# A graph-network kernel: moving dot products, a check and a clearing step inside its preparation

## The chip, the cores and the metric

The kernel runs on one core of a Trainium2 chip. The metric is the device time of one execution in microseconds (us). Engines are named as in the profile: PE is the matrix engine, DVE the vector engine, ACT the scalar engine, POOL the general-purpose engine that also issues the indirect gathers, SP the engine that issues most transfers. PE's clock has two levels, 1.2 and 2.4 GHz; the profile gives the granted share of the higher one.

## The reference

The input is a graph of 6250 nodes with 64 features each and 206250 edges, sorted by destination (`dst`). Each edge has 64 attributes. Four graph layers follow one another, each with a residual and a layer norm. The first one weights its edges, and only it matters here in detail:

```
pa  = sigmoid(edge_attr @ ps_w.T)            # one weight per edge: a dot product of 64 terms
h   = segment_sum(pa * (x * cj)[src], dst)   # sum over the edges of a node
x   = layernorm(x + h * ci)
```

The other three layers sum unweighted rows: a two-step mean aggregation, one with both edge directions, and a plain sum followed by two matrix products. The kernel does these with a dense matrix of edge counts (how many edges run from node a to node b), which it builds once.

## The kernel before

Nodes are cut into 50 blocks of 125. The kernel has three parts.

**Preparation** (to about 131 us). The kernel must find where each block's edges begin in the sorted list. It counts by sampling, then gathers short stretches of the list around each boundary ("low" and then "windows", tile EW) and counts again on DVE (lines 528 to 536). The result `below5` goes to DRAM (`all_dram`, SP line 1159) and comes back in another shape (tile ST, line 1161). From ST, DVE makes the index tables (lines 538 to 562); `V["index"]` marks the moment at which POOL may gather the first keys (`slots_of(0)`: KS from `src`, and PW, the edge weights, from `pa_dram`). A second copy of the starts, `below`, goes to DRAM as `wst_dram` (lines 1168 and 1169) and comes back shifted by one (tile nxt, line 1172); lines 564 to 568 compare the two, which is one part of an overflow verdict kept in `over`.

For the first two blocks the edge weights also have to be ready. `dot(1, 1)` and `dot(0, 1)` multiply the attributes (tile ea) with ps_w and reduce them to pac, for the odd and the even block of a pair; ACT takes the sigmoid; SP's `store_pa(0)` writes the odd block's weights to `pa_dram`, from where POOL gathers PW. Each dot counts up `dot_ready`; at 2, SP may load the attributes of the next pair into ea (`load_attr(1, 1)` and `load_attr(1, 0)`).

Before the build, DVE clears pad columns and pad rows of the tile pairs (lines 570 to 574). `V["slots"]` marks it, and ACT waits for it before it writes counts there.

**The build** (to about 1411 us): 25 turns, two blocks each, the first and the last written out and 23 in a loop. In a turn, `make_keys` (on DVE) turns gathered keys into two numbers per edge, PE transposes them (`turn_keys`), ACT copies them (`keys_kept`), DVE spreads them (tile kl, line 689) and makes one-hot rows in 25 groups g (KOH, LOH, and KWH with weights). PE multiplies these into counts (`windows`), ACT writes the counts into pairs, PE turns them, SP stores both forms. Group 3 also computes the next odd block's dots (`dot_of(1, i + 1)`), group 15 the next keys, group 20 the next even block's dots. POOL gathers the next turn's rows (tile G, 30 gathers) and keys; `rows_of` waits until PE has used the old rows.

**The passes** (from 1444 us): five sweeps over the stored counts, bound to what SP loads and PE multiplies. They begin once the verdict is known: DVE sums `over` and the degrees into total (lines 735 to 741), PE adds over partitions, DVE compares, and every engine reads the result.

Each engine runs its own instruction list in order, and waits by semaphores; so the order of the lines in a function is the order of the work on its engine.

Of the kernel before, what the change touches and what calls it, by code (L numbers as in the profile page):

```python
# [7 lines left out]
F32 = mybir.dt.float32  # L8
# [4 lines left out]
ALU = mybir.AluOpType  # L13
ACT = mybir.ActivationFunctionType
AX = mybir.AxisListType.X

P = 128
N, E, D = 6250, 206250, 64
BN = 125
# [3 lines left out]
WGRP = -(-NB * WB // P)  # L23
WT = 2
WE = WT * P
# [21 lines left out]
PITCH = P  # L47
# [77 lines left out]
def build(nc, x_t, cj_t, ci_t, src, dst, samples, edge_attr, ps_w, w1, b1, w2, b2, w3, w3o, b3s, b3i, b3o,  # L125
# [16 lines left out]
    with ExitStack() as ctx:  # L142
        def sb(name, shape, dt, c=ctx):
            return c.enter_context(nc.sbuf_tensor(name, shape, dt))

        def sem(name):
            return ctx.enter_context(nc.semaphore(name))
# [28 lines left out]
        below = sb("below", [P, TCOLS], F32)  # L176
# [3 lines left out]
        nxt = sb("nxt", [P, TCOLS], F32)  # L180
# [6 lines left out]
        over = sb("over", [P, 9], F32)  # L187
# [23 lines left out]
        pac = sb("pac", [P, BT], F32)  # L211
# [36 lines left out]
        pairs = sb("pairs", [P, 4, NB * PITCH // 2], BF16)  # L248
        slots = pairs[:, :, :].bitcast(FP8)
        with ExitStack() as lay0:  # L250
# [4 lines left out]
            ea = sb("ea", [P, BT, D], F32, lay0)  # L255
# [32 lines left out]
        spans = [slice(0, GT), slice(GT, BT)]  # L288
# [11 lines left out]
        dve_step = sem("dve_step")  # L300
        settled_waits = sem("settled_waits")
        y_stored, bst_stored = sem("y_stored"), sem("bst_stored")
        order_in, wst_stored, next_in = sem("order_in"), sem("wst_stored"), sem("next_in")
# [13 lines left out]
        zero_stored, pa_stored = sem("zero_stored"), sem("pa_stored")  # L317
# [37 lines left out]
        V = {}  # L355
# [33 lines left out]
        def settled(e):  # L389

            e.sem_inc(settled_waits, 1)

        def need(e, s, v):

            if not isinstance(v, int) or v > 0:
                e.wait_ge(s, v)
# [4 lines left out]
        def _(e):  # L401
            st = Count(dve_step)

            def step(ins, wait=True):
                v = st(ins)
                if wait:
                    e.wait_ge(dve_step, v)
                return v
# [102 lines left out]
            dotr = Count(dot_ready)  # L511

            def dot(b, have):

                e.wait_ge(ea_in[b], 16 * have)
                half = (AT if b else GT) // 2
                for t in (spans[b].start, spans[b].start + half):
                    ins = e.tensor_tensor(ea[:, t:t + half, :], ea[:, t:t + half, :],
                                          psw[:, :].unsqueeze(1).to_broadcast([P, half, D]), ALU.mult)
                    v = step(ins, False)  # L520
                e.wait_ge(dve_step, v)

            dot(1, 1)
            dotr(e.tensor_reduce(pac[:, spans[1]], ea[:, spans[1], :], AX, ALU.add))
            dot(0, 1)
            dotr(e.tensor_reduce(pac[:, spans[0]], ea[:, spans[0], :], AX, ALU.add))

            e.wait_ge(win_in, 16 * WGRP)
            step(e.tensor_copy(T3[:, :, :], WD))
            step(e.tensor_tensor(T3[:, :, :], T3[:, :, :], thr[:, 0:WGRP].unsqueeze(2).to_broadcast([P, WGRP, WE]), ALU.subtract))  # L530
# [1 line left out]
            for c in range(1, WN):  # L532
                step(e.tensor_scalar(T2, T3[:, :, :], c - 0.5, None, ALU.is_lt))
                step(e.tensor_reduce(nxt[:, 0:WGRP], T2, AX, ALU.add))
                step(e.tensor_tensor(below5[:, :, c], nxt[:, 0:WGRP], below[:, 0:WGRP], ALU.add))
            V["all"] = st.now

            e.wait_ge(all_in, 16)
            odds = ST[:, :].rearrange("p (t c) -> p t c", c=2)
# [21 lines left out]
                step(e.tensor_scalar(RC[:, :].rearrange("p (i b) -> p i b", b=2)[:, :, b], table[0:BN, 4 + b, :], 1.0, None, ALU.max))  # L561
            step(e.reciprocal(RC[:, :], RC[:, :]), False)

            e.wait_ge(next_in, 16)
            step(e.tensor_tensor(nxt[:, 0:WGRP], nxt[:, 0:WGRP], below[:, 0:WGRP], ALU.subtract), False)
            e.wait_ge(dve_step, st.now)
            step(e.tensor_scalar(nxt[:, 0:WGRP], nxt[:, 0:WGRP], float(WE), 0.0, ALU.subtract, ALU.max))
            step(e.tensor_reduce(over[:, 2:3], nxt[:, 0:WGRP], AX, ALU.add), False)

            e.wait_ge(zero_stored, 16)  # L570
            pad = pairs[:, 0:2, :].rearrange("p b (h c) -> p (b h) c", c=PITCH // 2)[:, :, BN // 2:PITCH // 2]
            step(e.memset(pad, 0.0), False)
            step(e.memset(pairs[96:P, 2:4, :].bitcast(F32), 0.0))
            V["slots"] = st.now

            ohr, owr = Count(oh_ready), Count(ow_ready)
            mvr, x3r = Count(mv_ready), Count(x3_ready)
# [34 lines left out]
            def dot_of(b, k):  # L612

                e.wait_ge(ea_in[b], 16 * (k + 1))
                if b == 1:
                    e.wait_ge(pa_stored, 16 * k)
                half = (AT if b else GT) // 2
                for t in (spans[b].start, spans[b].start + half):
                    ins = e.tensor_tensor(ea[:, t:t + half, :], ea[:, t:t + half, :],  # L619
                                          psw[:, :].unsqueeze(1).to_broadcast([P, half, D]), ALU.mult)  # L620
                    step(ins, t > spans[b].start)
                dotr(e.tensor_reduce(pac[:, spans[b]], ea[:, spans[b], :], AX, ALU.add))
# [25 lines left out]
            def one_hot(to, g, n, col, width):  # L648


                full = [P, n, width // 2, 2]
                s0 = slot_of(g)
                twos = iota_key[:, 0:width].rearrange("p (c s) -> p c s", s=2).unsqueeze(1).to_broadcast(full)
                want = kl[:, col * BN + OG * g:col * BN + OG * g + n, :].unsqueeze(2).to_broadcast(full)
                return e.tensor_tensor(to[:, s0:s0 + n, :].rearrange("p t (c s) -> p t c s", s=2), twos, want, ALU.is_equal)  # L655

            def weighted(g, n):

                t0, t1 = max(FT, OG * g), OG * g + n
                s0 = slot_of(g) + t0 - OG * g  # L660
                full = [P, t1 - t0, K2 // 2, 2]
                hot = KOH[:, s0:s0 + t1 - t0, :].rearrange("p t (c s) -> p t c s", s=2)
                for c in range(2):
                    w = ph[:, c, t0 - FT:t1 - FT, :].unsqueeze(2).to_broadcast(full)
                    ins = e.tensor_tensor(KWH[:, c, s0:s0 + t1 - t0, :].rearrange("p t (c s) -> p t c s", s=2), hot, w, ALU.mult)  # L665
                return ins
# [17 lines left out]
            def build_turn(i, first=False, last=False):  # L684

                e.wait_ge(keys_out, i + 1)
                need(e, oh_ready, GR * i)
                flat = KPF[:, 0:2 * BN].unsqueeze(2).to_broadcast([P, 2 * BN, 2])
                step(e.tensor_copy(kl[:, :, :], flat))
                for g in range(GR):  # L690
                    if g % 2 == 0:
                        m = min(2, GR - g)
                        need(e, win_ready, GR * i + (g - 4 if 6 <= g < GR - 1 else min(g - 5, 0)))
                        v = step(one_hot(KOH, g, m * OG, 0, K2), False)
                        ins = one_hot(LOH, g, m * OG, 1, P)
                        if g + m > SPLIT:
                            e.wait_ge(dve_step, v)
                            ins = weighted(g, m * OG)
                        ohr(ins, m)
                    if g == 1:  # L700
                        e.wait_ge(dst_in, 16 * (i + 1))
                        step(e.tensor_scalar(dlc[:, :], dstc[:, :], base[:, bass.ds(2 * i, 1)], None, ALU.subtract))  # L702
                        e.sem_inc(dlc_made, 1)
                    if g == 3 and not last:
                        dot_of(1, i + 1)
                    if g == 8:
                        planes()
                    if g in OHAT:
                        if OHAT[g] == 0:
                            e.wait_ge(sig_ready, 2 * i + 2)  # L710
                        weights_of_edges(i, OHAT[g])
                    if g == 15 and not last:
                        make_keys(i + 1)
                    if g in (16, 17) and not first:
                        rows_stats(i - 1, g - 16)
                    if g == 20 and not last:
                        dot_of(0, i + 1)
                    if g in (21, 23) and not first:
                        rows_done(i - 1, (g - 21) // 2)
# [12 lines left out]
                e.wait_ge(src_in[b], 16 * (TURNS // 2 + 1))  # L732


            e.wait_ge(degs_kept, NB)
            step(e.memset(total[:, 1:2], 0.0))
            step(e.memset(total[:, 2:3], 1.0), False)
# [331 lines left out]
        def _(e):  # L1069
# [52 lines left out]
            def store_pa(i):  # L1122

                e.wait_ge(sig_ready, 2 * i + 1)
                settled(e)
                first = first_of(2 * i + 1)
                e.dma_start(pa_dram[bass.ds(first, AE)].rearrange("(p t) -> p t", t=AT), pac[:, spans[1]]).then_inc(pa_stored, 16)
# [26 lines left out]
            load_src(1, 1)  # L1154

            e.wait_ge(zero_stored, 16)
            store_pa(0)
            e.wait_ge(dve_step, V["all"])
            e.dma_start(all_dram.rearrange("(g p l) -> p g l", p=P, l=WN), below5[:, :, :]).then_inc(all_stored, 16)
            e.wait_ge(all_stored, 16)  # L1160
            e.dma_start(ST[:, :], bass.AP(tensor=all_dram.tensor, offset=0, ap=[[2 * BN, TURNS], [1, 2 * BN + 2]])).then_inc(all_in, 16)

            e.wait_ge(dot_ready, 2)
            load_attr(1, 1)
# [639 lines left out]
```

## Time and profile before

| | us |
|---|---|
| median of 3 timed runs | 2228.83 (2227.6 to 2230.0) |
| the profiled execution, its own time | 2213.99 |
| its span, first to last instruction | 2212.3 |
| DVE busy | 1664.1 (75%) |
| PE busy | 1889.0 (85%) |
| POOL busy | 982.8 (44%) |
| mean granted PE clock | 0.928 |

The page of the profile gives totals per engine, a strip of 40 slices, the chain of work that ended last, and the costliest groups. The timeline lists an engine's instructions by start, length, line, operation and tiles; what it was idle for stands in brackets with the event that ended the wait. The chain of waits follows the end back to what released it. Issue-to-landing times of a transfer count from the issuing instruction to its semaphore.

### The profile page before, as it was taken

What the parts mean: (1) busy time and instruction counts of PE and PEld (TensorE: products, weight loads), DVE (VectorE), ACT (ScalarE), POOL (GpSimd) and SP (SyncE); (2) the same over time, 40 slices, a digit from 0 to 9 for tenths busy, and PEclk for the clock granted to TensorE, in tenths of its full rate; (3) what the DMA queues carried; (4) which work ended last, traced back from release to release, by engine and by line L of the source; (5) the groups of instructions that cost most, each with busy time, mean ns of one, the idle gap of its engine ahead of it and who ended that gap; (6) DMA issues with size and microseconds to landing.
All of it is one profiled execution on the core that took longest, in us unless ns stands there. A gap on an engine that the chain in (4) does not pass through costs nothing.

```text
span 2212.3 us, 54852 instructions
## 1 busy us (share of the span) xinstructions
PE 1889.0 (85%) x17515; PEld 1415.3 (64%) x17515; DVE 1664.1 (75%) x3718; ACT 1201.2 (54%) x2727; POOL 982.8 (44%) x846
## 2 busy tenths in 40 slices
PE   1027888888888888888888888889999999999998
PEld 1027777777777777777777777745555555555555
DVE  5768999999999999999999999455566744443332
ACT  0017777777777777777777777656665500111111
POOL 3537667777777777777777777000000000000001
PEclk9999888888888888888888899999999999999999
DMA  3434443444444444444444444277676698888985
GB/s 116 92 87 125 121 121 121 126 136 134 139 122 122 134 132 140 132 122 121 122 140 127 144 124 123 77 298 276 262 276 254 259 313 276 289 272 243 298 283 141
DMA packets 232165, 383.94 MB, mean 174 GB/s; under 512 B 61306, under 2 KB 170385, under 8 KB 228653
## 3 DMA queue, kind: packets, MB, share of 16 engines
q1 hardware_dynamic: 202858, 352.37, 46.8%
q0 software_dynamic: 29248, 30.84, 7.5%
q8 instruction: 30, 0.49, 0.1%
q14 instruction: 29, 0.24, 0.0%
HBM read 296.55 MB, written 86.48 MB: 173 GB/s over the span
## 4 chain that ended last, share of the span: by engine, by line
DVE 41%; PE 35%; issue 15%; ACT 3%; POOL 2%; DMA 2%; DVEq 1%; SPq 0%; ACTq 0%; POOLq 0%
PE PS L1714 27%; DVE KWH L665 8%; DVE OHW L681 7%; DVE LOH L655 5%; DVE KOH L655 5%; DVE ea L619 5%; PE PS L1697 2%; PE PS L1597 2%; POOL G L975 2%; ACT spare L1476 2%; PE PS L1689 1%; PE PS L1574 1%; DMA wst_dram<-below 1%; PE PS L1587 1%; POOL EW L975 1%
## 5 line engine op out<-in xcount | busy, mean ns | idle before, releaser
L975 POOL DMA_INDIRECT G<-y_dram,srcc x750 | 850.7, 1134 | 326.0 <-issue 215.1
L1714 PE MATMUL PS<-ring,XB 125*128 125x500 fp8e4 (+1 forms) x3250 | 693.6, 368 | 2.3 <-issue 2.3
L1357 ACT ACTIVATE pairs<-PS 128x500 fp8e4<-128x500 f32 (+1 forms) x650 | 397.7, 623 | 307.9 <-PE PS L1574 209.6
L1574 PE MATMUL PS<-KOH,LOH 128*128 128x100 f16 x3125 | 415.9, 226 | 148.6 <-DVE KWH L665 108.1
L1714 PEld LDWEIGHTS PS<-ring,XB 125*128 125x128 f16 x3250 | 318.4, 99 | 316.0 <-issue 4.5
L1574 PEld LDWEIGHTS PS<-KOH,LOH 128*128 128x128 f16 x3125 | 267.6, 107 | 226.7 <-issue 157.5
L1063 POOL DMA_DIRECT2D out<-OUTS x12 | 15.9, 1323 | 805.3 <-DVE OUTS L892 749.9
L1597 PE MATMUL PS<-W,Y 125*64 125x140 f32 x2500 | 371.2, 301 | 0.0
L1386 ACT ACTIVATE pairs<-PS 125x1024 fp8e4<-125x1024 f32 (+1 forms) x350 | 326.6, 933 | 20.2 <-PE PS L1587 20.1
L1597 PEld LDWEIGHTS PS<-W,Y 125*64 125x64 f32 x2500 | 312.0, 145 | 24.2 <-issue 4.1
L1577 PE MATMUL PS<-KWH,LOH 128*128 128x100 f16 x3500 | 312.2, 223 | 0.0
L1577 PEld LDWEIGHTS PS<-KWH,LOH 128*128 128x128 f16 x3500 | 267.4, 106 | 0.0
L655 DVE TENSOR_TENSOR LOH<-iota_key,kl 128x1280 f16<-128x1280 f16 (+1 forms) x325 | 257.4, 792 | 0.0
L1587 PE MATMUL PS<-ident_b,pairs 128*128 128x128 bf16 x2500 | 227.8, 240 | 26.8 <-ACT pairs L1386 25.6
L665 DVE TENSOR_TENSOR KWH<-KOH,ph 128x1000 f16<-128x1000 f16 (+1 forms) x400 | 227.1, 608 | 0.0
L655 DVE TENSOR_TENSOR KOH<-iota_key,kl 128x1000 f16<-128x1000 f16 (+1 forms) x325 | 212.6, 654 | 15.8 <-DVE dlc L702 5.1
L1375 ACT ACTIVATE W<-PS 128x500 f32<-128x500 f32 x350 | 210.3, 601 | 0.0
L681 DVE TENSOR_SCALAR OHW<-iota_f,dlc,pac 128x110 f32<-128x110 f32 x750 | 201.9, 361 | 3.0
L1587 PEld LDWEIGHTS PS<-ident_b,pairs 128*128 128x128 fp8e4 x2500 | 173.8, 108 | 37.4 <-issue 37.3
L1619 PE MATMUL PS<-OHW,G 128*64 128x110 f32 x1500 | 170.8, 264 | 0.0
L1454 ACT ACTIVATE AGT<-PS 128x500 f32<-128x500 f32 (+1 forms) x65 | 37.1, 571 | 242.9 <-PE PS L1714 239.3
L1476 ACT ACTIVATE spare<-ring 125x500 fp8e4<-125x500 fp8e4 (+1 forms) x260 | 152.6, 590 | 0.8 <-issue 0.8
(218 smaller groups left out, 1726.2 us busy)
## 6 DMA issues: line engine op xcount, KB each, us to landing
ring<-at_dram SPq DMA_DIRECT2D x240, 640.0 KB, 5.3
at_dram<-pairs SPq DMA_DIRECT2D x50, 800.0 KB
a_dram<-pairs SPq DMA_DIRECT2D x50, 768.0 KB
ring<-a_dram SPq DMA_DIRECT2D x60, 640.0 KB, 5.1
ea<-edge_attr SPq DMA_DIRECT2D x26, 1216.0 KB
ea<-edge_attr SPq DMA_DIRECT2D x26, 960.0 KB
G<-y_dram,srcc POOLq DMA_INDIRECT x750
ring<-at_dram SPq DMA_DIRECT2D x20, 320.0 KB, 3.4
```

Of the source, the lines that this page charges most:

```text
L655: return e.tensor_tensor(to[:, s0:s0 + n, :].rearrange("p t (c s) -> p t c s", s=2), twos, want, ALU.is_equal)
L665: ins = e.tensor_tensor(KWH[:, c, s0:s0 + t1 - t0, :].rearrange("p t (c s) -> p t c s", s=2), hot, w, ALU.mult)
L681: ins = e.tensor_scalar(OHW[:, t, 0:FD], iota_f[:, 0:FD], dlc[:, t:t + 1], pac[:, t:t + 1], ALU.is_equal, ALU.mult)
L975: e.indirect_dma_start(out=to, out_offset=None, in_=table, in_offset=bass.IndirectOffsetOnAxis(ap=index, axis=axis)).then_inc(s, 16)
L1357: e.activation(to, frm, ACT.Copy, scale=CSC, saturate=False).then_inc(cnt_out, 1)
L1375: e.activation(W[:, :, q0 + lo - FD:q0 + n - FD], frm, ACT.Copy, scale=1.0 / PSC).then_inc(w_out, 1)
L1386: e.activation(slot, frm, ACT.Copy, saturate=False, accum_out=degc[:, b, n:n + 1]).then_inc(tr_out, 1)
L1574: ins = e.matmul(PS[:, g % 2, at], LOH[:, t, :], KOH[:, t, :], start=True, stop=True)
L1577: ins = e.matmul(PS[:, 2 + g % 2, at], LOH[:, t, :], KWH[:, c, t, :], start=c == 0, stop=c == 1)
L1587: ins = e.matmul(banks[:, k, :], slots[:, b, h * PITCH:(h + 1) * PITCH], ident_b[:, :], start=True, stop=True)
L1597: ins = e.matmul(PS[0:D, 7, 320:320 + 2 * DT], Y[:, h, :], W[0:BN, h, :], start=h == 0, stop=h == NB - 1)
L1714: ins = e.matmul(sums, XB[:, PLANE[p], h, 0:P], moving, start=h == 0, stop=h == NB - 1)
```

## The change

Four moves; no instruction of the computation is added or taken away.

- The two first dot products no longer run ahead of the window counts. `dot(1, 1)` stands behind them, between the store of `below5` and the wait for ST; `dot(0, 1)` stands behind the index tables, ahead of the first `make_keys`.
- The comparison of starts (the wait for nxt and three small instructions) moves from the preparation to the end of the build, ahead of the sum of `over`.
- The clearing of the pads becomes a function that is called in the first turn, behind the one-hots of groups 0 and 1.
- On SP, `store_pa(0)` moves behind the round trip of `below5`.

```diff
@@ vector
-            dot(1, 1)
-            dotr(e.tensor_reduce(pac[:, spans[1]], ea[:, spans[1], :], AX, ALU.add))
-            dot(0, 1)
-            dotr(e.tensor_reduce(pac[:, spans[0]], ea[:, spans[0], :], AX, ALU.add))
-
             e.wait_ge(win_in, 16 * WGRP)
             step(e.tensor_copy(T3[:, :, :], WD))
...
             V["all"] = st.now
+            dot(1, 1)
+            dotr(e.tensor_reduce(pac[:, spans[1]], ea[:, spans[1], :], AX, ALU.add))
 
             e.wait_ge(all_in, 16)
...
             step(e.reciprocal(RC[:, :], RC[:, :]), False)
 
-            e.wait_ge(next_in, 16)
-            step(e.tensor_tensor(nxt[:, 0:WGRP], nxt[:, 0:WGRP], below[:, 0:WGRP], ALU.subtract), False)
-            e.wait_ge(dve_step, st.now)
-            step(e.tensor_scalar(nxt[:, 0:WGRP], nxt[:, 0:WGRP], float(WE), 0.0, ALU.subtract, ALU.max))
-            step(e.tensor_reduce(over[:, 2:3], nxt[:, 0:WGRP], AX, ALU.add), False)
-
-            e.wait_ge(zero_stored, 16)
-            pad = pairs[:, 0:2, :].rearrange("p b (h c) -> p (b h) c", c=PITCH // 2)[:, :, BN // 2:PITCH // 2]
-            step(e.memset(pad, 0.0), False)
-            step(e.memset(pairs[96:P, 2:4, :].bitcast(F32), 0.0))
-            V["slots"] = st.now
+            dot(0, 1)
+            dotr(e.tensor_reduce(pac[:, spans[0]], ea[:, spans[0], :], AX, ALU.add))
+
+            def clear_pads():
+
+                e.wait_ge(zero_stored, 16)
+                pad = pairs[:, 0:2, :].rearrange("p b (h c) -> p (b h) c", c=PITCH // 2)[:, :, BN // 2:PITCH // 2]
+                step(e.memset(pad, 0.0), False)
+                step(e.memset(pairs[96:P, 2:4, :].bitcast(F32), 0.0))
+                V["slots"] = st.now
...
                         ohr(ins, m)
+                        if g == 0 and first:
+                            clear_pads()
...
+            e.wait_ge(next_in, 16)
+            step(e.tensor_tensor(nxt[:, 0:WGRP], nxt[:, 0:WGRP], below[:, 0:WGRP], ALU.subtract))
+            step(e.tensor_scalar(nxt[:, 0:WGRP], nxt[:, 0:WGRP], float(WE), 0.0, ALU.subtract, ALU.max))
+            step(e.tensor_reduce(over[:, 2:3], nxt[:, 0:WGRP], AX, ALU.add), False)
             e.wait_ge(degs_kept, NB)
@@ sync
             e.wait_ge(zero_stored, 16)
-            store_pa(0)
             e.wait_ge(dve_step, V["all"])
             e.dma_start(all_dram.rearrange("(g p l) -> p g l", p=P, l=WN), below5[:, :, :]).then_inc(all_stored, 16)
             e.wait_ge(all_stored, 16)
             e.dma_start(ST[:, :], bass.AP(tensor=all_dram.tensor, offset=0, ap=[[2 * BN, TURNS], [1, 2 * BN + 2]])).then_inc(all_in, 16)
+            store_pa(0)
```

## Rows read from the trace of the kernel before

**Rows 1.** Stretches: length, busy PE, PEld, DVE, ACT, POOL, clock, DMA, GB/s
```profile
66.00:131.50 65.50, 1.30 (x6) 1.18 (x6) 39.18 (x47) 0.47 (x2) 35.51 (x33) 1.00 0.43 101
...
182.30:1367.80 1185.50, 1037.62 (x12251) 918.22 (x12250) 1125.18 (x2462) 887.02 (x1820) 871.73 (x742) 0.87 0.43 130
```

**Rows 2.** Chain of waits, 64 to 131.6 us: start, length, what
```profile
64.69 5.72 DMA ea<-edge_attr
...
103.17 3.98 DMA all_dram<-below
...
110.90 13.32 DMA wst_dram<-below
124.24 3.03 DMA nxt<-wst_dram
```

**Rows 3.** Timeline of DVE, 70 to 140 us: start, length, instruction, idle before
```profile
70.44 2.76 DVE L518 TENSOR_TENSOR ea<-ea,psw 128x1216 f32<-128x1216 f32 x2 [4.54 <-DMA ea<-edge_attr]
...
75.83 2.22 DVE L518 TENSOR_TENSOR ea<-ea,psw 128x960 f32<-128x960 f32 x2
...
80.15 1.48 DVE L529 CAST T<-EW 128x2560 f32<-128x2560 int32 x1
...
109.16 0.41 DVE L540 TENSOR_TENSOR gaps<-ST 25x250 f32<-25x250 f32 x1 [6.02 <-DMA ST<-all_dram]
...
112.89 0.47 DVE L562 RECIPROCAL RC<-RC 125x50 f32<-125x50 f32 x1
127.30 0.17 DVE L565 TENSOR_TENSOR nxt<-nxt,below 128x10 f32<-128x10 f32 x1 [13.94 <-DMA nxt<-wst_dram]
...
127.91 0.14 DVE L572 MEMSET pairs<- 128x100 uint32 x1
...
131.53 0.23 DVE L599 CAST KF<-KS 125x128 f32<-125x128 int32 x1
...
139.09 2.75 DVE L619 TENSOR_TENSOR ea<-ea,psw 128x1216 f32<-128x1216 f32 x2
```

**Rows 4.** Timeline of POOL, 65 to 151 us
```profile
65.08 0.95 POOL L975 DMA_INDIRECT EW<-dst_p,starts  x1 [0.30 <-issue]
...
82.75 3.60 POOL L975 DMA_INDIRECT G<-y_dram,srcc  x1 [0.30 <-issue]
...
112.60 1.20 POOL L975 DMA_INDIRECT KS<-src_p,kidx  x1 [19.09 <-DVE ends L559]
...
150.92 1.53 POOL L975 DMA_INDIRECT PW<-pa_dram,pidx  x1 [13.72 <-DMA pa_dram<-pac]
```

**Rows 5.** Issue to landing of the last window gather, issued at 65.08
```profile
DMA to landing us min/median/max: 6.1/6.1/6.1
```

**Rows 6.** Transfers' issue to landing (last column, us): PW of turns 0 and 1
```profile
PW<-pa_dram,pidx POOLq DMA_INDIRECT x1, 10.5
...
PW<-pa_dram,pidx POOLq DMA_INDIRECT x1, 5.0
```

**Rows 7.** Timeline of SP's transfers, 78 to 149 us
```profile
78.28 0.37 SPq L1127 DMA_DIRECT2D pa_dram<-pac  x1
...
108.67 1.70 SPq L1120 DMA_DIRECT2D ea<-edge_attr  x2
...
148.57 0.35 SPq L1127 DMA_DIRECT2D pa_dram<-pac  x1
```

**Rows 8.** Timeline of PE in turn 0, its wait at group 12
```profile
159.62 0.27 PE L1574 MATMUL PS<-KOH,LOH 128*128 128x100 f16 x1 [2.14 <-DVE KWH L665]
```

**Rows 9.** Line 689, one per turn: all, then from 230 to 300 us
```profile
L689 DVE CAST kl<-KPF x25: 420/421/423, 135.6 to 1367.8; 128x500 f16<-128x500 f32 x25
...
L689 DVE CAST kl<-KPF x2: 420/420/421, 239.4 to 290.5; 128x500 f16<-128x500 f32 x2
```

**Rows 10.** Timeline of DVE: keys in turn 1, and the verdict's first step
```profile
216.53 0.23 DVE L599 CAST KF<-KS 125x128 f32<-125x128 int32 x1 [5.94 <-DMA PW<-pa_dram,pidx]
...
1440.58 0.06 DVE L736 MEMSET total<- 128x1 f32 x1
```

## Prediction

> **What bounds the kernel now.** I read the stretches first, then the chain of waits inside the stretch that the change touches, then the timelines of DVE, POOL and SP there. From 66 to 131.5 us nothing is full: PE works 1.3 us of 65.5, DVE 39 and POOL 36 [rows 1]. So this stretch is a sequence of waits, and its length is that of one chain. The chain [rows 2] goes: the first attributes land (5.72 us), DVE does both dot products and the window counts, `below5` goes out to DRAM (3.98), ST comes back, then SP's writes of `wst_dram` take 13.32 and nxt another 3.03, and only then come the comparison, the pads and the first `make_keys`, at 131.53 [rows 3]. The reader should see two things there: DVE sits idle 6.02 us for ST and 13.94 us for nxt, and the dots stand ahead of the counts, though the counts feed the longer chain. The loop after it, 182.3 to 1367.8 us, is another matter: DVE is busy 1125.18 of 1185.5 us [rows 1], and the turns follow each other at 51.1 to 51.3 us [rows 9]: 290.5 - 239.4 = 51.1, and (1367.8 - 290.5) / 21 = 51.3. Its body is left alone, so what counts is how much earlier it starts.
>
> **Part 1, the dots leave the head of the counts.** The counts then wait only for the last window gather: issued at 65.08 [rows 4], landed 6.1 later [rows 5], so 71.2. They began at 80.15 [rows 3]; 8.9 us are gained. From their first instruction to the store of `below5` they take 103.17 - 80.15 = 23.0 us [rows 2, 3], so the store starts at 94.2, and ST is there after the same round trip, 109.16 - 103.17 = 6.0, at 100.2.
>
> **Part 2, dot(1, 1) under that round trip.** It takes 75.83 - 70.44 = 5.4 us [rows 3]: 94.2 to 99.6, with 0.6 us to spare. It is costed at nothing; without the cover it would cost its 5.4. SP is not blocked by it any more, since `store_pa(0)` now stands behind ST's load. That store was issued at 78.28, 2.45 us after the dot's end at 75.83 [rows 3, 7] (sigmoid, then SP's read of an address), so now at about 102.1. Turn 1 shows how soon POOL may follow such a store: issued at 148.57, PW's gather at 150.92 [rows 4, 7], 2.35 us. So POOL may gather PW from 104.4 on.
>
> **Part 3, index tables, dot(0, 1), keys.** The tables took from 109.16 to 112.89 + 0.47 = 113.36, 4.2 us [rows 3]: now 100.2 to 104.4. KS's gather followed ST by 112.60 - 109.16 = 3.4 us [rows 3, 4], so it starts at 103.6, and PW's 1.5 later (1.20 of KS and a 0.30 pause) at 105.1, behind the 104.4 above; the moved store costs nothing here. How late PW lands is the unknown of the sum. In turn 0 it took 10.5 us, in turn 1 5.0 [rows 6]. The former was issued at 114.1, behind SP's two attribute loads of 108.67 and the `wst_dram` writes of 110.90 [rows 2, 7]. In the new order those loads wait for `dot_ready` 2 and so come after PW's issue (below). I take 5.0: PW at 110.1. Meanwhile dot(0, 1) takes 80.15 - 75.83 = 4.3 us [rows 3], 104.4 to 108.7, under the wait for PW, 1.4 us to spare. `make_keys(0)` starts at 110.1 instead of 131.53: **21.4 us earlier**. The wait for nxt (13.94) is off the path altogether.
>
> **Part 4, the pads.** They took 131.53 - 127.91 = 3.6 us, a pause of some 0.7 us included [rows 3]. They stood on the path ahead of the keys and still do behind the first one-hots. Is there cover there? DVE works without a gap through turn 0, and PE waits for it, 2.14 us at group 12 [rows 8], where the pads already lie behind. What hangs on group 12 is POOL: it may gather turn 1's rows only after PE's sums there, and in turn 1 DVE waits 5.94 us for PW behind those gathers [rows 10]. So the pads' **3.6 us count in full** against the 21.4; the lower bound is 2.9 without the pause. ACT waits for `V["slots"]`, later than before relative to the keys, with two groups of counts in hand and DVE not yet at group 2.
>
> **Part 5, the comparison.** 127.91 - 127.30 = 0.6 us [rows 3] move to the end of the build, ahead of the sum whose first step is at 1440.58 [rows 10]. DVE was the last to come there, and all engines wait for the verdict: **0.6 us lost** (bounds 0 and 0.6). nxt has landed long before.
>
> **What moves with them on SP.** `load_attr(1, 1)` waits for both dots, so it goes out at about 108.7 + 1.3 (an address read) = 110.0 against 108.67 now [rows 7], the second 1.3 later, then the `wst_dram` writes until about 126 (13.3 us), behind which `store_pa(1)` stands on SP. Group 3 of turn 0 wants those attributes 139.09 - 131.53 = 7.6 us after the keys' start [rows 3], plus 3.6 for the pads: 121.3. They land at 115.7 by 5.72 [rows 2], at 120.5 by the slow 10.5 of [rows 6]: in time by either. `store_pa(1)` was issued 148.57 - 131.53 = 17.0 us after the keys' start [rows 3, 7]: now at 110.1 + 17.0 + 3.6 = 130.7, behind SP's release at 126. POOL's twelve row gathers left over from turn 0 end about 121 and hold KS of turn 1 back to there; it is wanted at group 15, half a turn behind group 3's 121.
>
> **The sum.** 21.4 - 3.6 - 0.6 = 17.2 us. The profiled execution took 2213.99 us (span 2212.3 and 1.7 around it): 2196.8. The timed median stands 14.8 us above that execution, and I take the gain off it unscaled, since the stretch holds transfers and DVE work and hardly any PE: 2228.83 - 17.2 = 2211.6, 0.8% less.
>
> **A rule against it.** dot(0, 1) and PW's gather now overlap. [Rows 4] have a gather of 3.60 us at 82.75, during the counts, against 0.95 for the one at 65.08. The Trainium skill, page "SBUF — State Buffer", section "Who interferes with whom", says that a DVE instruction with two SBUF inputs shuts out a POOL instruction that reads SBUF for its whole length; by that rule PW's gather would be held until the dot's products end, and the trace bears out the stretching, not that this instruction alone does it.
>
> **The rivals.**
> - *Forecast, chance 0.74*: as above. Its own range: 2208.9 if PW lands under dot(0, 1) (1.4), the pause goes (0.7) and the comparison is free (0.6); 2215 if dot(1, 1) or PW come late by some 3.
> - *PW's gather is stretched by the dot, 0.08*: 3.60 instead of 0.95, so the keys come 2.7 us later: 2214.3. For it: that row. Against: PW's gather of turn 1 took 1.53 amid DVE's busiest turn [rows 4]. The page's rule works as this rival.
> - *The change does not bring the keys forward as far as it says, 0.09*: PW takes 10.5 us again, as a property of the gather and not of its neighbours; keys at 115.6, a gain of 11.7: 2217.1. For it: the same gather in the same turn. Against: turn 1's 5.0, and an idle DMA between 94 and 110 in the new order.
> - *Slower, or nothing, 0.09*: the wait for PW in turn 1 (5.94 us, [rows 10]) comes back in later turns, because the loop is entered with the engines at other distances from each other (pads behind the one-hots, POOL's leftovers later). POOL is near its limit: 871.73 busy plus 742 pauses of 0.30 are 1094 of 1185.5 us [rows 1, 4]. It decides from three returns on: 17.2 / 5.94 = 2.9. Two to three returns leave the time within 0.2% (0.05); five give 2211.6 + 29.7 = 2241 (0.04). Against it: after turn 1 the turns sit at 51.1 to 51.3 us at once [rows 9], although turns 0 and 1 were quite unlike the rest (the two together 239.4 - 135.6 = 103.8).
>
> **How the numbers follow.** The likeliest is 2211.6. A difference under about 0.2%, 4.5 us, is not told from no change here. Faster by more than that are the forecast, the stretched gather and the late PW, 0.74 + 0.08 + 0.09 = 0.91; 0.05 same; 0.04 slower. The range goes from 2208.9 less 1.2 (the runs' spread about their median) and another 1.2 for a loop whose turns settle 0.05 us apart, 2206.5, to the late PW's 2217.1 plus 1.2, rounded to 2218.5; only the last rival lies outside.
>
> **What would show it.** The first count at about 71 us, ST's wait filled by a dot, `make_keys(0)` near 110, line 689 first near 114 and second near 164.5 (182.3 less 21.4, plus 3.6), 25 turns ending 17 to 18 us earlier, passes of the same length. It is wrong if the keys start after 116, if DVE waits for attributes at group 3, if line 689 shows turns over 51.5 us after turn 1, or if SP is still at the `wst_dram` writes when turn 0 wants its weights stored.

## The result and the profile after

The changed kernel is faster by more than was forecast: median 2195.96 us (2191.66 to 2209.35, 4 runs) against 2229.41 us (2227.6 to 2231.66, 4 runs), a ratio of 0.9862 with an interval of 0.9825 to 0.99. The forecast was 2211.6, range 2206.5 to 2218.5, so the time lies 10.5 us below the range's lower end. The profiled execution, however, took 2209.35 us, and that of before 2213.99: 4.6 us apart. Three differences, 33, 17 (forecast) and 5 us, have to be brought together.

First the preparation. These are lines of DVE's timeline of the changed kernel, 65 to 165 us, answering to [rows 3] (start, length, instruction, idle time before).

```profile
71.84 1.50 DVE L524 CAST T<-EW 128x2560 f32<-128x2560 int32 x1 [5.89 <-DMA EW<-dst_p,starts]
...
95.07 2.76 DVE L518 TENSOR_TENSOR ea<-ea,psw 128x1216 f32<-128x1216 f32 x2
97.86 2.69 DVE L533 TENSOR_REDUCE pac<-ea 128x38 f32<-128x2432 f32 x1
101.66 0.41 DVE L537 TENSOR_TENSOR gaps<-ST 25x250 f32<-25x250 f32 x1 [1.11 <-DMA ST<-all_dram]
...
105.78 2.16 DVE L518 TENSOR_TENSOR ea<-ea,psw 128x960 f32<-128x960 f32 x2
107.97 2.15 DVE L562 TENSOR_REDUCE pac<-ea 128x30 f32<-128x1920 f32 x1
110.04 0.22 DVE L595 CAST KF<-KS 125x128 f32<-125x128 int32 x1
...
115.98 0.14 DVE L568 MEMSET pairs<- 128x100 uint32 x1
116.84 2.73 DVE L569 MEMSET pairs<- 32x3200 f32 x1 [0.72 <-issue]
...
121.32 2.75 DVE L615 TENSOR_TENSOR ea<-ea,psw 128x1216 f32<-128x1216 f32 x2
...
164.56 0.42 DVE L685 CAST kl<-KPF 128x500 f16<-128x500 f32 x1
```

The reader should see that each forecast mark of the preparation is met: counts at 71.8 (forecast 71.2), ST's wait filled by dot(1, 1) but for 1.11 us, `make_keys(0)` at 110.04 (110.1) with no wait for PW ahead of it, pads in 3.6 us, attributes there at group 3, the second turn at 164.56 (164.5) instead of 182.3 [rows 1]. The preparation and turn 0 are 17.8 us shorter. SP's queue in the same timeline, in answer to [rows 7], and POOL's, in answer to [rows 4]:

```profile
102.09 0.38 SPq L1129 DMA_DIRECT2D pa_dram<-pac  x1
111.11 1.69 SPq L1122 DMA_DIRECT2D ea<-edge_attr  x2
...
126.46 0.38 SPq L1174 DMA_DIRECT2D nxt<-wst_dram  x1
130.83 0.35 SPq L1129 DMA_DIRECT2D pa_dram<-pac  x1
```
```profile
73.76 4.29 POOL L977 DMA_INDIRECT G<-y_dram,srcc  x1 [0.30 <-issue]
...
105.10 1.20 POOL L977 DMA_INDIRECT KS<-src_p,kidx  x1 [9.34 <-DVE ends L556]
106.60 1.07 POOL L977 DMA_INDIRECT PW<-pa_dram,pidx  x1 [0.30 <-issue]
```

SP was free of nxt at 126.5, 4.4 us before it had to store turn 1's weights. What was gained to here is then given back in the loop of this execution: its last turn began at 1362.0, before at 1367.8 [rows 9], 5.8 us apart. So the mark "25 turns ending 17 to 18 us earlier" was missed in this execution, and one of the signs of being wrong, turns over 51.5 us after turn 1, did appear. The waits of DVE in 164 to 1345 us name the reason (engine, line, releaser: us in total, times, longest):

```profile
DVE KF L595 <- DMA PW<-pa_dram,pidx: 20.7, 6, 6.5
```

In the execution before it was 8.1 us in two waits, the longer being the 5.94 of [rows 10]. So the wait for PW of turn 1 came back five times, which the forecast had as its slower rival. The five returns cost 14.2 us together, 1.7 to 5.1 each, and not 5.94 each. The other wait of before, 2.1 us, was in turn 23, which took 53.7 us: one return was already there, hidden in the mean of 51.3 that the prediction took from [rows 9]. POOL's and DVE's timelines of turns 2 and 3 (they begin at 222.3 and 273.3) show one such case:

```profile
242.94 0.94 POOL L977 DMA_INDIRECT PW<-pa_dram,pidx  x1 [5.05 <-issue]
253.53 1.41 POOL L977 DMA_INDIRECT G<-y_dram,srcc  x1 [9.65 <-PE PS L1621]
...
298.63 1.19 POOL L977 DMA_INDIRECT KS<-src_p,kidx  x1 [0.30 <-issue]
300.13 2.19 POOL L977 DMA_INDIRECT PW<-pa_dram,pidx  x1 [0.30 <-issue]
```
```profile
306.61 0.24 DVE L595 CAST KF<-KS 125x128 f32<-125x128 int32 x1 [5.12 <-DMA PW<-pa_dram,pidx]
```

POOL stands idle until PE has used the old rows (9.65 us, to 31.2 us into turn 2), then gathers 30 row tiles back to back, and only behind them stand KS and PW, issued 25.3 and 26.8 us into turn 3. DVE wants them at 28.1. Where PW is issued by 22.9 us, no turn waits; at 26.8 or later every one does. At 25.6 some turns wait and some do not; turns 7 and 8 show one of each. From the timelines of POOL and SP in turn 7, and of POOL, SP and DVE in turn 8:

```profile
508.58 0.94 POOL L977 DMA_INDIRECT PW<-pa_dram,pidx  x1 [0.30 <-issue]
509.72 0.41 SPq L1145 DMA_DIRECT2D a_dram<-pairs  x1
```
```profile
559.75 0.94 POOL L977 DMA_INDIRECT PW<-pa_dram,pidx  x1 [0.31 <-issue]
558.95 0.41 SPq L1145 DMA_DIRECT2D a_dram<-pairs  x1
564.60 0.25 DVE L595 CAST KF<-KS 125x128 f32<-125x128 int32 x1 [2.10 <-DMA PW<-pa_dram,pidx]
```

In turn 7 SP's store of counts goes out 1.1 us behind PW's gather, in turn 8 0.8 us ahead of it. All seven traced executions with the late key gathers of these two kernels and of two between them (below) sort in this way: in 50 turns with PW at 25.6 us the first such store came 1.0 to 2.1 us later, and PW was there 2.8 us after its issue at the latest; in 15 it came between 0.8 us ahead and 0.3 us behind, PW was used 4.3 to 4.9 us after its issue, and DVE waited 1.5 to 2.2 us. A shift of about one us between two queues goes with a wait or none. No run moved the stores alone, so that they are the cause is not shown.

### The profile page after: what moved, and what is told of

It reads as the page before. It is cut to its first block, busy times and chain, and to the rows that moved or that the text cites. A ratio compares the mean times of both kernels' runs of the same rounds, so it can differ in the third digit from the quotient of the medians.

```text
span 2207.7 us, 54854 instructions
## 1 busy us (share of the span) xinstructions
PE 1876.1 (85%) x17515; PEld 1401.5 (63%) x17515; DVE 1663.4 (75%) x3718; ACT 1203.0 (54%) x2727; POOL 971.1 (44%) x846
## 4 chain that ended last, share of the span: by engine, by line
PE 46%; DVE 27%; issue 13%; POOL 6%; ACT 4%; DMA 2%; DVEq 1%; SPq 0%; ACTq 0%; POOLq 0%
PE PS L1716 27%; PE PS L1599 6%; DVE KWH L661 6%; POOL G L977 4%; DVE OHW L677 4%; DVE LOH L651 3%; DVE ea L615 3%; DVE KOH L651 3%; PE PS L1576 3%; PE PS L1699 2%; PE PS L1589 2%; PE PS L1579 2%; PE PS L1621 2%; ACT spare L1478 2%; DMA PW<-pa_dram,pidx 1%
## 5 line engine op out<-in xcount | busy, mean ns | idle before, releaser
L1576 PE MATMUL PS<-KOH,LOH 128*128 128x100 f16 x3125 | 405.0, 223 | 168.0 <-DVE KWH L661 115.5
L1576 PEld LDWEIGHTS PS<-KOH,LOH 128*128 128x128 f16 x3125 | 262.5, 106 | 246.2 <-issue 167.4
L1579 PE MATMUL PS<-KWH,LOH 128*128 128x100 f16 x3500 | 301.0, 219 | 0.0
L1579 PEld LDWEIGHTS PS<-KWH,LOH 128*128 128x128 f16 x3500 | 259.0, 104 | 0.0
L1589 PE MATMUL PS<-ident_b,pairs 128*128 128x128 bf16 x2500 | 220.0, 235 | 36.6 <-ACT pairs L1388 33.9
L1589 PEld LDWEIGHTS PS<-ident_b,pairs 128*128 128x128 fp8e4 x2500 | 167.9, 105 | 47.2 <-issue 46.7
L1621 PE MATMUL PS<-OHW,G 128*64 128x110 f32 x1500 | 176.0, 269 | 0.0
L1621 PEld LDWEIGHTS PS<-OHW,G 128*64 128x64 f32 x1500 | 148.6, 141 | 10.5 <-issue 0.2
```

The lines of the kernel that those rows point to most:

```text
L1576: ins = e.matmul(PS[:, g % 2, at], LOH[:, t, :], KOH[:, t, :], start=True, stop=True)
L1579: ins = e.matmul(PS[:, 2 + g % 2, at], LOH[:, t, :], KWH[:, c, t, :], start=c == 0, stop=c == 1)
L1589: ins = e.matmul(banks[:, k, :], slots[:, b, h * PITCH:(h + 1) * PITCH], ident_b[:, :], start=True, stop=True)
L1621: ins = e.matmul(PS[0:D, 6, 0:FD], G[:, t, :], OHW[:, t, 0:FD], start=t == 0, stop=t == GT - 1)
```

## The experiments

**Theory:** the 14.8 us by which the timed median of before stood above its profiled execution are such waits, more of them in those executions; they are no fixed part of the time, and each execution draws its own number. **Rival:** the change brings some 33 us by itself, and the profiled execution is the odd one.

**Once more.** No edit.

> The changed kernel once more, beside the kernel before on the same chip. Theory: in the build loop DVE waits for the weights PW of the next keys in some turns and not in others, so executions of one kernel differ by 2 to 6 us per such wait, and the extra gain over the 17.2 us of the preparation (33 us between the first medians) is fewer of these waits. Then the times of the changed kernel spread over some 15 us again (2190 to 2210), those of the kernel before lie near 2228, and the profile shows the preparation 17 to 18 us shorter and several turns of 53 us and more. Rival: the extra gain is a constant of the change (a shorter pass or a higher clock); then the times lie within 3 us of each other and the turns are alike.

Median 2196.9 (2195.81 to 2207.98, 6 runs) against 2222.45 (2214.22 to 2238.03, 12 runs), ratio 0.9893 (0.9857 to 0.993). The profiled execution took 2197.92 us, with one wait for PW in its view of waits, 130 to 1400 us:

```profile
DVE KF L595 <- DMA PW<-pa_dram,pidx: 7.0, 1, 7.0
```

One wait and 2197.9 us here, six waits (20.7 us) and 2209.4 us above: the same kernel, 13.7 us apart in the waits and 11.4 in the time. Both kernels spread, that of before by 24 us, the changed one by 12. Two of the expectations were missed: the profile has one turn over 53 us (turn 1, 58.3) and not several, and the median of before was 2222 and not near 2228.

**Early keys.** POOL gathers KS and PW of turn k + 1 ahead of the last six row gathers for turn k, instead of behind them; the same edit in both kernels.

```diff
-            def prepare(k, par, loads):
+            def keys_of(k):
                 e.wait_ge(key_made, k)
                 e.wait_ge(key_tr, k)
                 settled(e)
                 slots_of(k)
+            def prepare(k, par, loads, last=False):
                 e.wait_ge(src_in[par], 16 * loads)
                 for r in range(LR):
+                    if r == LR - 1 and not last:
+                        keys_of(k + 1)
                     e.wait_ge(ow_used, LR * (k - 1) + r + 1)
...
```

> The kernel before, with POOL's two key gathers (KS, PW) of a turn moved ahead of the last six row gathers of the turn ahead, some 8 us sooner. Theory: no turn waits for PW any more, all turns from 2 on take about 51.05 us; from the second start of a turn at 182.3 the last one then begins at 182.3 + 23 x 51.05 = 1356.5, and timed and profiled times agree: about 2203 us, 25 less than the kernel before. Rival (waits for PW have no part in the timed median): 2225 to 2231 as before.

> The changed kernel with the same move of the key gathers. Theory: last turn begins at 164.6 + 23 x 51.05 = 1338.7, time about 2186 us; the distance to the kernel before with the same move is the preparation alone, 17.2 us. Rival: the change brings 33 us by itself, so the distance stays near 33.

Before with early keys: 2205.77 us (2203.77 to 2209.67, 7 runs), ratio to before 0.9923 (0.9895 to 0.9951). Changed with early keys: 2190.3 (2186.53 to 2193.42, 6 runs), ratio 0.9848 (0.9816 to 0.988). Neither profile has a wait for PW in the loop; every turn from the second on takes 51.0 to 51.3 us (turn 1 among them, which waited 5.9 to 7.4 us for PW in all seven executions traced with late keys), and the spread falls from 24 and 12 us to 6 and 7. The two are 15.5 us apart, near the sum's 17.2 and far from 33. Profiled time and timed median now agree, 2205.76 and 2205.77 in the one kernel, 2190.03 and 2190.3 in the other. The theory holds and the rival falls, though the times came out 3 to 4 us above the expected 2203 and 2186, and before gained 16.7 us by early keys, not 25. The rows of line 689 (before) and 685 (changed) in the view of that one line, of the two kernels with early keys (ns shortest/median/longest, first to last start in us):

```profile
L689 DVE CAST kl<-KPF x25: 420/421/422, 136.7 to 1358.7; 128x500 f16<-128x500 f32 x25
```
```profile
L685 DVE CAST kl<-KPF x25: 420/421/423, 114.3 to 1340.5; 128x500 f16<-128x500 f32 x25
```

The last turns begin 18.2 us apart; 4.6 of it (the 0.6 of the comparison among them) are lost up to the verdict, and 2.2 come back in the passes (774.0 and 771.8 us from the verdict's first step on). Stretches from the last turn on, of before with early keys and then of the changed kernel with early keys (columns as in [rows 1]):

```profile
1358.70:1400.00 41.30, 37.54 (x476) 32.87 (x475) 34.02 (x81) 32.03 (x66) 19.59 (x17) 0.99 0.32 94
1400.00:1430.00 30.00, 21.88 (x239) 19.11 (x237) 6.03 (x24) 16.36 (x38) 0.00 (x0) 0.97 0.30 94
```
```profile
1340.50:1381.80 41.30, 38.41 (x452) 33.70 (x451) 31.62 (x76) 29.83 (x62) 16.86 (x17) 0.91 0.31 94
1381.80:1416.50 34.70, 25.28 (x265) 22.14 (x262) 8.97 (x33) 18.82 (x42) 0.00 (x0) 0.90 0.27 89
```

The granted clock was 0.91 and 0.90 in the one and 0.99 and 0.97 in the other; that PE ran slower there fits the longer end. From the start of the last turn to the verdict's first step, the 13 traced executions sort by this clock, whatever the kernel: 76.0 us at 0.90 (three), 72.8 to 74.4 at 0.94 or 0.95 (five), 71.4 to 72.0 at 0.97 or 0.98 (five). So most of the 4.6 us is no part of the change: with only the pads put back it is 72.0 us at 0.97. No run set the clock by itself.

**The parts, on early keys.** With the waits gone, runs of one kernel agree within 3 to 7 us and parts of more than that can be told apart. These four kernels were timed later than the two above (the kernel before, timed along with them, had a median of 2222.45 then and 2215.02 now), so a difference of 2 or 3 us across the two is not certain. In each case a part of the change is put back to its old place: in the first the comparison and the pads, in the second the dots and the pads, in the third the pads, in the fourth the dots.

```diff
@@ the comparison put back
             dotr(e.tensor_reduce(pac[:, spans[0]], ea[:, spans[0], :], AX, ALU.add))
+            e.wait_ge(next_in, 16)
...
@@ the pads put back
+            clear_pads()
...
-                        if g == 0 and first:
-                            clear_pads()
@@ the dots put back
+            dot(1, 1)
+            dot(0, 1)
             e.wait_ge(win_in, 16 * WGRP)
...
+            store_pa(0)
             e.wait_ge(dve_step, V["all"])
```

> Of the change only the dot products and the store of the weights are moved; comparison and pads stand as before; the key gathers are early, so the kernel before with early keys (2205.8 us) is the reference. Theory: the wait for nxt sets the end of the preparation, and SP's attribute loads and the writes of the second copy of the starts now wait for the second dot, 2.4 us later than before (111.1 against 108.7). So the first keys start some 2 us later than before and the time is about 2208. Rival (each part brings its own share; the dots leave the head of the counts and bring 8.9 us): 2197.

2209.05 us (2206.24 to 2209.87, 10 runs): 3.3 more than before with early keys. The dots' move alone brings nothing; the first keys start 0.8 us later (133.39 against 132.63), and the rest of the 3.3 is turns of 51.2 in place of 51.1 us. DVE's and SP's timelines of this kernel show why:

```profile
129.16 0.17 DVE L565 TENSOR_TENSOR nxt<-nxt,below 128x10 f32<-128x10 f32 x1 [19.18 <-DMA nxt<-wst_dram]
```
```profile
110.95 1.68 SPq L1131 DMA_DIRECT2D ea<-edge_attr  x2
112.67 0.62 SPq L1179 DMA_DIRECT2D wst_dram<-below  x1
...
126.17 0.38 SPq L1183 DMA_DIRECT2D nxt<-wst_dram  x1
```

All that DVE gained it waits for nxt (19.18 us instead of 13.94, [rows 3]), and nxt is used 1.9 us later than there, 1.0 later than in the profile of before with early keys (128.16), as SP's loads ahead of it now wait for the second dot.

> Only the comparison is moved to the end of the build; dots and pads as before; early keys. Theory: what comes next is the gather of the first PW, which lands 10.5 us after its issue behind SP's attribute loads, at 124.6; pads are cleared under that wait. Keys at 124.6 instead of 131.5, less 0.6 at the end: 2205.8 - 6.3 = 2199.5. Rival (the whole idle time for nxt, 13.9 us, is gained): 2192.

2199.29 us (2197.73 to 2200.54, 4 runs): 6.5 less than before with early keys, not the 13.9 of the wait taken off the path. Next in line was PW, with the pads under the wait, and hardly sooner KS, issued at 113.8 and landed 12.5 us later, at 126.3, as DVE's timeline and the table of DMA issues (out<-in, queue, operation, count, median us from issue to landing) of this kernel show:

```profile
126.61 0.23 DVE L598 CAST KF<-KS 125x128 f32<-125x128 int32 x1 [8.42 <-DMA PW<-pa_dram,pidx]
```
```profile
KS<-src_p,kidx POOLq DMA_INDIRECT x1, 12.5
```

> The changed kernel with early keys (2190.3 us), pads cleared ahead of the first keys again. Theory (the pads count in full at either place, as DVE is never idle in turn 0): keys start 3.6 us later, turn 0 takes 46.7 instead of 50.5 us, second turn starts at 164.4 as against 164.8; 2190. Rival (behind the first one-hots they were covered): 2194.

2188.42 us (2186.82 to 2190.92, 4 runs), with 2190.3 for the changed kernel with early keys: no difference that these runs can tell. The keys started at 113.90 instead of 110.27, turn 0 took 46.8 instead of 50.5 us, the second turn began at 164.7 and 164.8. The pads' move is worth nothing here; the 3.6 us count at either place.

> Comparison and pads moved, dots as before; early keys. Theory: the keys wait for PW until 124.6 as with the comparison alone, but the pads are no longer under that wait and cost their 3.6 us in turn 0: 2203. Rival (PW's 10.5 us were chance and it lands 5 us after its issue at 114.1): keys at 119, about 2197.5.

2201.69 us (2200.04 to 2204.99, 5 runs): slower than the comparison alone by 2.4, where 3.6 were expected. The keys waited 11.09 us for PW, to 124.46, and the pads then cost their time in turn 0. With the dots in their old place, moving the pads loses. DVE's timeline of this kernel:

```profile
124.46 0.23 DVE L596 CAST KF<-KS 125x128 f32<-125x128 int32 x1 [11.09 <-DMA PW<-pa_dram,pidx]
```

So neither large part does it alone: -3.3 and +6.5 us apart, 15.5 together (17.3 with the pads left where they were). The dots' move, by way of `dot_ready`, holds SP's 2.2 MB of attributes, and the writes of `wst_dram` behind them, back until PW has been gathered; without that the comparison's move ends in a wait for PW. Which of the two transfers made KS and PW late was not separated.

**Are the waits rarer by the change?** In the first comparisons the changed kernel lay 6 us above its level with early keys, the kernel before 17 to 24; but beside the runs of the parts the kernel before lay only 9 above it (2215.02, 14 runs). Four kernels with late keys, the orders of before and after and two between, were run together.

> The kernel before, itself, for its profile and its spread. Its level without waits for PW is 2205.8 us (early keys). Theory (the waits come by chance, from an orbit of POOL and PE in the loop that a jitter of 1 us tips, alike for all kernels): its median lies 5 to 20 us above that level, and about as far as that of the changed kernel lies above its own. Rival (the change itself makes the waits rarer): 15 us or more above, where the changed kernel stays under 8.

> The changed kernel a third time. Level without waits 2190.3 us. Theory (chance): as far above it as the kernel before is above 2205.8, within 5 us. Rival (rarer waits by the change): 4 to 7 us above, however far the kernel before is.

> The changed kernel with the pads cleared ahead of the keys, late key gathers as in both kernels. Level without waits 2188.4 us. If the place of the pads set the distance of POOL and DVE at the loop's entry, and with it the number of waits, this one lies as far above its level as the kernel before (15 us or more), the changed kernel much less; if the waits are chance, it lies as far above as the changed kernel, within 5 us.

> Only the comparison moved, late key gathers as in both kernels. Level without waits 2199.3 us. Chance: the same distance above its level as the others, 5 to 20 us. If the order of the dots mattered to the waits, it would go with the kernel before and not with the changed one.

| late keys | median, range (runs) | same with early keys | above it |
|---|---|---|---|
| before | 2222.09, 2213.99 to 2230.06 (12) | 2205.77 | 16.3 |
| changed | 2200.58, 2193.0 to 2211.65 (6) | 2190.3 | 10.3 |
| changed, pads back | 2203.13, 2196.97 to 2219.27 (12) | 2188.42 | 14.7 |
| comparison alone | 2210.15, 2206.6 to 2230.34 (12) | 2199.29 | 10.9 |

All four lie 10 to 16 us above their level. Before and changed differ by 6 in this, one more than "chance" had asked for (by 4 if all 29 runs of before that were timed beside these are taken, median 2220.16), and the changed kernel lies further above its level than "rarer by the change" allowed. The profiled executions of the four had 10.7 us of waits for PW (3 times), 22.3 (6), 10.2 (3) and 25.4 (7), in the order of the table. Taking these waits off the profiled times, of all seven executions with late keys, leaves the level with early keys within 2 us in five; before lay 3.6 above it here, the comparison alone 5.6, most of that in the stretch up to the verdict, at the clock of 0.90. Some 6 to 7 us of each distance are the wait of turn 1, which was always there; the rest is drawn. Here the ratio of changed to before was 0.9891 (0.9858 to 0.9924). Whether the change makes the waits somewhat rarer stays open; that they are in all four and vary from one execution to the next by more than either large part brings alone (7.0 to 22.3 us in three executions of the changed kernel) is shown.

## Why the prediction was right or wrong

- **Preparation: right in its size, and in its marks to 1.5 us.** Counts, round trip, index tables, keys and turn 0 stand within 1.5 us of the forecast each. The end of the sum, 17.2 us, is 18.2 at the last turn and 15.5 in the time between the two kernels once the waits are away. One mark hid two errors that cancelled: the count began 0.6 us late and ST took 0.6 us longer, so the tables came 1.4 us late; PW landed sooner than the 5.0 us taken, 3.4 at most after its issue at 106.6, so dot(0, 1) and not PW set the keys' start.
- **The step that failed** is the one from the profiled execution to the median: "The timed median stands 14.8 us above that execution, and I take the gain off it unscaled". I treated the 14.8 as a fixed surplus of timed runs. It was mostly waits for PW, which one execution has more of and another fewer: the kernel before has a level of 2205.8 without them and was timed between 2211.9 and 2245.4. In the changed kernel the same term, timed median less profiled execution, measured -13.4, -1.0 and -11.1 us in the three comparisons, and 0.3 or less in both kernels with early keys. The timed executions have no trace; that their surplus is these waits is shown by its going with them. The size of the first result is in part luck: the two kernels lay 33 us apart there, 25.6 in the second comparison and 19.6 to 21.5 in the last. The forecast for a profiled execution, 2196.8, stood in the text, and with one wait (7.0 us) the changed kernel took 2197.92.
- **The slower rival** named the right wait and the right place, and gave it the wrong part: as something the change might add. It was already in the runs of before. [rows 10] held one such wait of 5.94 us in turn 1; POOL's load of 1094 in 1185.5 us said that others could come; and the gap between profiled and timed runs said that they did. Turns of 51.2 us [rows 9] only showed that this one execution was lucky, and the mean of 51.3 had a turn of 53.7 in it. The rival's price was too high: it took each return at 5.94 us, and they cost 1.5 to 5.4 in the traces.
- **Late PW: a row read rightly.** The 10.5 us of [rows 6] were due to what SP had queued ahead of it, the loads or the writes of `wst_dram` behind them. With these ahead (comparison alone) KS took 12.5 us; with the dots moved it took 2.9 in the same place, and PW 2.7.
- **The stretched gather** did not come. PW's gather took 1.07 us beside dot(0, 1), whose products ran from 105.78 to 107.94. By the rule of the Trainium skill, page "SBUF — State Buffer", section "Who interferes with whom", as I used it, it would have been held to their end; here it was not. The same section of the Trainium skill tells of a probe in which tensor_tensor did not stall a DMA, and this row agrees with that. Another row does not: a gather of 4.29 us (issued at 73.76, ending at 78.05) began 0.39 us into L525's product (73.37 to 76.20), was still open at its end, and ended behind a tensor_scalar of 76.44 to 77.93; one issued at 82.75 in the same place of the kernel before took 3.60 [rows 4]. The same section of the Trainium skill says that a tensor_scalar can lock the port pair; the end 0.12 us behind it agrees. Why one product held a gather and the other did not, no run tested.
- **Pads and comparison**: 3.6 and 0.6 us as forecast (turn 0 takes 50.5 instead of 46.7).

## What to carry to other kernels

A profile is one execution. Where its time differs from the timed median by more than the runs spread, find what the difference is made of before a gain is taken off the median; a wait that appears once or twice in a loop, behind an engine that is 92% full (POOL, 1094 of 1185.5 us), is the first suspect. Parts of a reordering need not add up: one of these brought nothing alone and was the condition for the other's full gain, so ask which transfers a moved step holds back or lets go. The key gathers moved ahead of the last rows brought 10 to 16 us to every kernel tried; with that and the pads in their old place the kernel took 2188.42 us, ratio to before 0.9869 (0.9837 to 0.9901), as fast as the changed one with early keys.

## What the runs showed of the hardware that was not expected

The landing of a small gather depends on what SP has queued: KS, 125 rows of 128 numbers, took 2.9 and 3.4 us where SP's attribute loads and `wst_dram` writes came later (dots moved; pads back), and 11.6 and 12.5 where both had been issued, the loads 2 to 4 us ahead of it (comparison and pads; comparison alone). And this loop, whose engines hold each other in several ways, has more than one order with the same instructions and the same data: in the first profile of the changed kernel PE let POOL go 28.4 to 31.3 us into a turn, PW was issued at 18.9 to 26.9 us from turn 2 on, and turn 3 took 56.4 us between two of 51.0; in the second the same turn 3 took 51.1.
